# Masking keys in a decoder's cross attention: bf16 mask products on TensorE against null-key copies made in the context

**Profiler page.** One profiled execution on the slowest core, in us unless ns is written; L12 is line 12 of the kernel. 1 busy time (PEld: TensorE's weight loads), 2 busy tenths in 40 slices (PEclk: granted clock), 3 DMA queues, 4 the chain that ended last, 5 costly groups with the idle time before them and its releaser, 6 DMA issues.

```text
span 1265.1 us, 28403 instructions
## 1 busy us (share of the span) xinstructions
PE 1143.2 (90%) x9795; PEld 973.7 (77%) x9795; DVE 948.8 (75%) x2176; ACT 712.7 (56%) x1127; POOL 735.5 (58%) x817
## 2 busy tenths in 40 slices
PE   6999999999999999999999999999983599999910
PEld 4788888888888888888888888888873488887810
DVE  3668787878778787878787787878775277777747
ACT  4666756666666666666766666666652133333317
POOL 4344475646565565746474655556464367777756
PEclk8999999999999999999999999999996699999965
DMA  7660210101010010101010100000000223332348
GB/s 225 237 181 26 73 42 13 41 15 35 17 31 25 23 37 10 38 14 39 17 35 17 31 25 23 29 18 21 8 24 28 66 78 101 90 95 82 94 133 284
DMA packets 62187, 76.61 MB, mean 61 GB/s; under 512 B 8539, under 2 KB 44388, under 8 KB 62145
## 3 DMA queue, kind: packets, MB, share of 16 engines
q1 hardware_dynamic: 52928, 59.06, 15.0%
q0 software_dynamic: 9216, 17.01, 4.1%
HBM read 35.73 MB, written 42.39 MB: 62 GB/s over the span
## 4 chain that ended last, share of the span: by engine, by line
PE 63%; DVE 13%; issue 11%; POOL 7%; ACT 2%; DMA 2%; POOLq 0%; DVEq 0%; SPq 0%; ACTq 0%
PE ps_work L1277 8%; PE ps_turned L1161 8%; PE ps_values L1263 7%; PE ps_scores L1249 6%; POOL result_rows L616 6%; PE ps_values L1165 3%; PE ps_work L1165 3%; PE ps_values L1166 2%; PE ps_values L1167 2%; PE ps_turned L1165 2%; PE ps_work L1166 2%; PE ps_work L1167 2%; PE ps_scores L1244 2%; PE ps_turned L1166 2%; PE ps_turned L1167 2%
## 5 line engine op out<-in xcount | busy, mean ns | idle before, releaser
L526 POOL TENSOR_TENSOR P<-P,rec 128x968 f32<-128x968 f32 x128 | 231.2, 1806 | 171.1 <-DVE rec L930 169.8
L918 DVE TENSOR_REDUCE top<-ps_scores 128x8 f32<-128x968 f32 x128 | 147.8, 1155 | 76.0 <-PE ps_scores L1249 72.5
L616 POOL DMA_INDIRECT result_rows<-kT,qT x160 | 158.1, 988 | 73.5 <-issue 48.9
L692 ACT ACTIVATE P<-shifted,rn 128x968 f32<-128x968 f32 x128 | 140.8, 1100 | 88.1 <-DVE shifted L921 87.9
L532 POOL DMA_INDIRECT routed_rows<-routed,slot x120 | 124.3, 1036 | 89.6 <-DVE slot L973 56.2
L928 DVE TENSOR_REDUCE total<-P 128x8 f32<-128x968 f32 x128 | 147.9, 1156 | 31.2 <-ACT P L692 27.8
L921 DVE TENSOR_TENSOR shifted<-ps_scores,top 128x968 f32<-128x968 f32 x128 | 149.3, 1166 | 5.5
L1263 PE MATMUL ps_values<-PT,V 121*64 121x128 f32 x2048 | 144.3, 281 | 3.8 <-ACT PT L644 3.5
L1161 PE MATMUL ps_turned<-ident,P 128*121 128x128 f32 x1024 | 143.8, 283 | 2.0 <-POOL P L526 1.8
L644 ACT ACTIVATE PT<-ps_turned 121x1024 f32<-121x1024 f32 x128 | 130.3, 1018 | 19.2 <-PE ps_turned L1161 15.8
L1161 PEld LDWEIGHTS ps_turned<-ident,P 128*121 128x121 f32 x1024 | 121.6, 183 | 23.1 <-issue 18.5
(11 more groups left out here) (213 smaller groups left out, 2393.2 us busy)
## 6 DMA issues: line engine op xcount, KB each, us to landing
routed_rows<-unused SPq DMA_DIRECT2D x20, 524.0 KB, 6.8
qT<-routed_rows SPq DMA_DIRECT2D x40, 262.0 KB, 2.7
qT<-result_rows SPq DMA_DIRECT2D x16, 512.0 KB, 4.6
xT<-in_xT_dram SPq DMA_DIRECT2D x16, 256.0 KB, 2.6
x_raw<-in_x_dram SPq DMA_DIRECT2D x16, 256.0 KB, 2.7
result_rows<-zeros SPq DMA_DIRECT2D x8, 512.0 KB, 6.5
result_rows<-x SPq DMA_DIRECT2D x16, 256.0 KB, 2.3
out_dram<-P SPq DMA_DIRECT2D x16, 256.0 KB, 3.3
```

The source lines that it names most:

```text
L526: pool.tensor_tensor(part, part, rec[half][:].unsqueeze(2).broadcast_to([T, HH, KEYS]), ALU.mult).then_inc(s["probs_normed"], 1)
L616: pool.indirect_dma_start(out=ys_d, out_offset=bass.IndirectOffsetOnAxis(ap=xg[u % RING][:, r, D:D + 1].bitcast(I32), axis=0), in_=yg[u % ...
L692: nc.scalar.activation(P[k % 2][:, HH * half:HH * (half + 1), :].rearrange("p h j -> p (h j)"), shifted[half][:].rearrange("p b h j -> p ( ...
L918: chain.link(v.tensor_reduce(top[:], scores, AX_X, ALU.max))
```

**Starting point.**

| what | value |
|---|---|
| median time | 1268.31 us |
| the profiled execution's own time | 1266.95 us |
| its span | 1265.1 us |
| TensorE matmul busy | 1143.2 us (90%) |
| VectorE busy | 948.8 us (75%) |
| GpSimd busy | 735.5 us (58%) |
| ScalarE busy | 712.7 us (56%) |

**Reference program.**

```python
q, k, v = to_heads(q), to_heads(k), to_heads(v)          # k, v = split(context @ Wkv)
k = concatenate([null_k, k]); v = concatenate([null_v, v])
sim = einsum('bhid,bhjd->bhij', q * s, k * s)
sim = where(pad(mask, one True for the null key), sim, -max)
attn = softmax(sim); out = einsum('bhij,bhjd->bhid', attn, v)
```

**Modification.** The context gets a 97th row. A valid key has its 96 features and 0 there; a masked key has zeros and 1. The key weights get the null key as their 97th row, so a masked key projects to the null key and its value to zero. The null key itself is column 120 of this context, no longer a copy. VectorE builds the masked context from the mask (loaded for each group, broadcast to 128 partitions) and counts the valid keys; the sum of probabilities is corrected by the count of hidden keys times the null key's probability. GpSimd splits the masked context instead of the loaded one. The selector and the mask products are gone.

```diff
-                mask_scores(k)
                 for i in range(HB):
                     score(k, 0, i)
...
-                              kT[...], start=False, stop=(i == HB - 1))
+                              kT[...], start=True, stop=True)
...
-                        mm3(bank(i)[:, 0:GB * S2], (wk_hi[:, at], wk_lo[:, at]),
+                        mm3(bank(i)[:, 0:GB * KEYS], (wk_hi[:, at], wk_lo[:, at]),
...
+            def mask_ctx(g):
+                dve.wait_ge(s["ctx_in"], g * 32 + 32)
+                wait(dve, s["ctxT_split"], g)
+                v.scalar_tensor_tensor(ctx_valid[:, :, 0:S2], mask_u8[:C + 1], less[:, 0:1], ctxT[:],
+                                       ALU.add, ALU.mult).then_inc(s["ctx_masked"], 1)
+                v.tensor_reduce(valid[:], mask_u8[:], AX_X, ALU.add).then_inc(s["valid_set"], 1)
+
+            dve.wait_ge(s["consts_ctx"], 1)
+            mask_ctx(0)
             dve.wait_ge(s["setup_qk"], 1)
...
+            def count_hidden(g):
+                dve.wait_ge(s["valid_set"], g + 1)
+                chain.link(v.tensor_scalar(hidden[:], valid[:], -float(S2), None, ALU.add))
...
-            def sum_probs(m, par, half):
+            def sum_probs(m, par, half, b):
                 dve.wait_ge(s["probs_done"], m)
                 part = P[par][:, HH * half:HH * (half + 1), :]
                 chain.link(v.tensor_reduce(total[half][:], part, AX_X, ALU.add))
+                chain.link(v.scalar_tensor_tensor(total[half][:], part[:, :, S2], hidden[:, b:b + 1], total[half][:],
+                                                  ALU.mult, ALU.add))
                 wait(dve, s["probs_normed"], m - 2)
                 v.reciprocal(rec[half][:], total[half][:]).then_inc(s["totals_done"], 1)
...
+                    if k == 0 and c:
+                        count_hidden(g)
...
                     if k == 2 and more(g):
                         self_residual(g + 1)
+                        mask_ctx(g + 1)
...
-                        pool.wait_ge(s["scores_done"], 2 * GB * (g + 1))
-                        select(g + 1)
                         self_scale(g + 1)
```

More of the change, by code:

```diff
@@ L125, in decoder @@
         unused = sb("unused", [128, FILL_ROWS // 128, DW])
[L126 to L129, removed]
+        less = sb("less", [C + 1, 1])
         wqk = sb("wqk", [D, D])
@@ L132, in decoder @@
         wq_hi, wq_lo = sb("wq_hi", [D, H * E], F32R), sb("wq_lo", [D, H * E], F32R)
-        wk_hi, wk_lo = sb("wk_hi", [C, H * E], F32R), sb("wk_lo", [C, H * E], F32R)
+        wk_hi, wk_lo = sb("wk_hi", [C + 1, H * E], F32R), sb("wk_lo", [C + 1, H * E], F32R)
         wv_hi, wv_lo = sb("wv_hi", [C, H * E], F32R), sb("wv_lo", [C, H * E], F32R)
@@ L138, in decoder @@
         wgT = sb("wgT", [D, X])
-        mask_u8 = sb("mask_u8", [128, S2], U8)
-        mask_f = sb("mask_f", [128, S2])
+        mask_u8 = sb("mask_u8", [128, GB, S2], U8)
+        valid, hidden = sb("valid", [128, GB]), sb("hidden", [128, GB])
         w1_all = sb("w1_all", [D, X, 2 * FI])
@@ L158, in decoder @@
         x1T_hi, x1T_lo = sb("x1T_hi", [D, GB, T], F32R), sb("x1T_lo", [D, GB, T], F32R)
-        ctxT = sb("ctxT", [C, GB, S2])
-        ctxT_hi, ctxT_lo = sb("ctxT_hi", [C, GB, S2], F32R), sb("ctxT_lo", [C, GB, S2], F32R)
+        ctxT = sb("ctxT", [C + 1, GB, S2])
+        ctx_valid = sb("ctx_valid", [C + 1, GB, KEYS])
+        ctxT_hi, ctxT_lo = sb("ctxT_hi", [C + 1, GB, KEYS], F32R), sb("ctxT_lo", [C + 1, GB, KEYS], F32R)
         qT = sb("qT", [128, HP, GB, T])
@@ L196, in decoder @@
         s = {}
-        for name in """self_in small_in causal_set wq_in wk_in wv_in wout_in ffn_in mask_in ident_set unused_set rows_set token_no zero_set consts setup_qk setup_done
-                       mask_set mask_lower null_set wq_scaled wq_his wq_split wk_his wk_split wv_split ctx_hi_set sel_set
+        for name in """self_in small_in causal_set wq_in wk_in wv_in wout_in ffn_in ident_set unused_set rows_set token_no zero_set consts setup_qk setup_done
+                       wq_scaled wq_his wq_split wk_his wk_split wv_split ctx_masked ctx_hi_set valid_set consts_ctx
                        x_in xT_in ctx_in xs_filled ys_filled x2_saved scattered
@@ L215, in decoder @@
             wqT_a, wkT_a = eb("wqT_a", [D, D]), eb("wkT_a", [D, D])
-            wq_f, wk_f, wv_f = eb("wq_f", [D, H * E]), eb("wk_f", [C, H * E]), eb("wv_f", [C, H * E])
+            wq_f, wk_f, wv_f = eb("wq_f", [D, H * E]), eb("wk_f", [C + 1, H * E]), eb("wv_f", [C, H * E])
         xgT_hi, xgT_lo = sb("xgT_hi", [D, SG], F32R), sb("xgT_lo", [D, SG], F32R)
@@ L309, in _ @@
             sp.dma_start(wv_self[:], wv_s).then_inc(s["self_in"], 16)
-            sp.dma_start(ctxT[:].rearrange("p b j -> p (b j)"), ctxT_in[0]).then_inc(s["ctx_in"], 16)
-            sp.dma_start(wk_f[:], wkv[:, 0:H * E]).then_inc(s["wk_in"], 16)
+            sp.dma_start(ctxT[:C].rearrange("p b j -> p (b j)"), ctxT_in[0]).then_inc(s["ctx_in"], 16)
+            sp.dma_start(mask_u8[:].rearrange("p b j -> p (b j)"),
+                         mask[0:GB].rearrange("(o b) j -> o (b j)", o=1).broadcast_to([128, GB * S2])).then_inc(s["ctx_in"], 16)
+            sp.dma_start(wk_f[:C], wkv[:, 0:H * E]).then_inc(s["wk_in"], 16)
+            sp.dma_start(wk_f[C:C + 1].rearrange("o (h e) -> o h e", h=H),
+                         null_kv[0:1, :].unsqueeze(1).broadcast_to([1, H, E])).then_inc(s["wk_in"], 16)
             sp.dma_start(g_col[:], g_norm.rearrange("(d o) -> d o", o=1)).then_inc(s["wq_in"], 16)
@@ L314, in _ @@
             sp.dma_start(x_raw[:], x[0:GB].rearrange("b t d -> t b d")).then_inc(s["x_in"], 16)
-            for half in range(2):
-                sp.dma_start(mask_u8[B * half:B * (half + 1), :], mask).then_inc(s["mask_in"], 16)
-                sp.dma_start(null_k[E * half:E * (half + 1), :], null_kv[0].rearrange("(e o) -> e o", o=1)).then_inc(s["mask_in"], 16)
             sp.dma_start(wv_f[:], wkv[:, H * E:2 * H * E]).then_inc(s["wv_in"], 16)
@@ L353, in load_ctx @@
                 sp.wait_ge(s["ctxT_split"], g)
-                sp.dma_start(ctxT[:].rearrange("p b j -> p (b j)"), flat_of(ctxT_in, g)).then_inc(s["ctx_in"], 16)
+                sp.wait_ge(s["valid_set"], g)
+                sp.dma_start(ctxT[:C].rearrange("p b j -> p (b j)"), flat_of(ctxT_in, g)).then_inc(s["ctx_in"], 16)
+                part = mask[g * GB:(g + 1) * GB] if isinstance(g, int) else mask[bass.ds(g * GB, GB)]
+                sp.dma_start(mask_u8[:].rearrange("p b j -> p (b j)"),
+                             part.rearrange("(o b) j -> o (b j)", o=1).broadcast_to([128, GB * S2])).then_inc(s["ctx_in"], 16)
             load_ctx(1)
@@ L453, in split_ctx @@
             def split_ctx(g):
-                pool.wait_ge(s["ctx_in"], g * 16 + 16)
+                pool.wait_ge(s["ctx_masked"], g + 1)
                 alone(pool)
-                pool.tensor_copy(ctxT_hi[:], ctxT[:]).then_inc(s["ctx_hi_set"], 1)
+                pool.tensor_copy(ctxT_hi[:], ctx_valid[:]).then_inc(s["ctx_hi_set"], 1)
                 pool.wait_ge(s["ctx_hi_set"], g + 1)
                 alone(pool)
[L460 to L466, removed]
+                pool.tensor_tensor(ctxT_lo[:], ctx_valid[:], ctxT_hi[:].bitcast(F32), ALU.subtract).then_inc(s["ctxT_split"], 1)
             chain.link(pool.memset(causal[:], 0.0))
@@ L471, in _ @@
             chain.link(pool.memset(neg_half[:], -0.5))
[L472 to L476, removed]
+            chain.link(pool.memset(less[:C], 0.0))
+            chain.link(pool.memset(less[C:C + 1], -1.0))
+            chain.link(pool.memset(ctxT[C:C + 1], -1.0))
+            chain.link(pool.memset(ctx_valid[:C, :, S2:KEYS], 0.0))
+            pool.memset(ctx_valid[C:C + 1, :, S2:KEYS], 1.0).then_inc(s["consts_ctx"], 1)
+            pool.wait_ge(s["consts_ctx"], 1)
             chain.link(pool.memset(zeros[:], 0.0))
@@ L480, in _ @@
             split_ctx(0)
-            select(0)
             for t in (before, ones_b):
@@ L671, in keep_kq @@
                     if i < HP:
-                        copy(kT[:, i, :, 0:S2], bank(i)[:, 0:GB * S2].rearrange("p (b j) -> p b j", b=GB)).then_inc(s["a_kept"], 1)
+                        copy(kT[:, i].rearrange("p b j -> p (b j)"), bank(i)[:, 0:GB * KEYS]).then_inc(s["a_kept"], 1)
                     else:
                         copy(qT[:, i - HP].rearrange("p b t -> p (b t)"), bank(i)).then_inc(s["a_kept"], 1)
-            act.wait_ge(s["wk_in"], 16)
+            act.wait_ge(s["wk_in"], 16 * 2)
             copy(wk_hi[:], wk_f[:]).then_inc(s["wk_his"], 1)
@@ L895, in _ @@
             v.tensor_tensor(wq_lo[:], wq_f[:], wq_hi[:].bitcast(F32), ALU.subtract).then_inc(s["wq_split"], 1)
[L896 to L899, removed]
             self_residual(0)
@@ L1021, in group @@
                     if p:
-                        sum_probs(cnt, (k + 1) % 2, 1)
+                        sum_probs(cnt, (k + 1) % 2, 1, (k - 1) % GB)
+                    if k == 0 and c:
```

(15 more changed lines are left out.)

**Forecast.** VectorE was taken to bound the stretch before x1's turn, so TensorE's saving becomes waiting: 1268.3 us plus 16 (15 from groups growing about 1 us each, about 1 at the start) gives 1284 us, range 1262 to 1301 us.

**After the run.** New time over old: 1.0432, so slower.

| | before | after |
|---|---|---|
| median time | 1268.6 us (4 runs) | 1320.71 us (4 runs, 1318.13 to 1332.97) |
| ratio | | 1.0432, 95% interval 1.0367 to 1.0496 |
| span of the profiled run | 1265.1 us | 1318.6 us |
| first maximum of the last group | 901.81 us | 955.01 us |
| one group, first maximum to first maximum | 58.1 us | 60.7 us |

What follows compares the result with a forecast made beforehand.

Steps and rivals of the forecast that it cites:

- Direction: Whole kernel: the changed kernel gets slower, chance 0.7; the same 0.1, faster 0.2.
- the main mechanism: Attention groups, first maximum to x1's turn: VectorE takes over the stretch, TensorE's saving turns into waiting at that turn.
- TensorE's saving: Score halves: dropping two mask products from each of 128 gives TensorE back about 28 us, 1.8 us a group.
- The masking ahead of the first group: Start, ahead of the first query-key setup: masking on VectorE adds about 1 us.
- the growth of a group: Each of 16 attention groups: about 1 us longer, 15 us over the kernel.
- the masking and the count: Once per group on VectorE: two operations on 480 columns, 1.2 us together, priced by a 0.69 us reduction over 512.
- the absorption: VectorE's stretch before x1's turn: small waits and the first score's 0.22 us absorb perhaps 1.6 us of 2.6 us.
- strongest other way: Whole kernel: VectorE has more slack, TensorE stays the limit and gets all 28 us, 1241 us; faster overall given 0.2.

**Why the prediction was wrong.**

**The main cause.** The change takes work off TensorE and gives VectorE about 3.0 us more in each group, in the stretch between the group's first maximum of the scores and the normalised x1, which TensorE must turn (transpose) before the next group's projections. VectorE sets the time of that turn: the stretch grew from 43.1 to 45.6 us, the rest of the group stayed at 15.1 us. When the correction of the sum was left out and the masking moved to the group's head, where VectorE waits about 3 us for scores, with TensorE's side of the change untouched, the kernel took 1261.91 us instead of 1320.71 us, 0.4% under the kernel before. A lowered clock of TensorE added some 12 to 15 us.

**Direction and the main mechanism: right.** The prediction said that VectorE runs nearly back to back in front of the turn, that TensorE's saving becomes a wait there, and that the kernel gets slower. The trace after shows that wait, 1.5 us a group against none listed before. The masking ahead of the first group was put at 1 us, and the first group's first maximum came 1.5 us later; how much of that is the masking's own was not tried.

**The step that failed: the growth of a group.** It was put at about 1 us, 2.6 us of new VectorE work less 1.6 us that small waits and an earlier first score would absorb, and it measured 2.5 us. The new work was 3.0 us: the masking and the count had been priced at 1.2 us together, from a reduction over 512 columns, and take 1.65 us, the masking alone 1.01 us. The larger error was the absorption, 0.5 us instead of 1.6 us, a term for which the prediction named no waits. Most of VectorE's waits in the stretch could not take in the new work. The largest one for TensorE, 1.26 us for the combined output in the group's first sequence, is 1.25 us after: no new VectorE work stands between the group's first maximum and that wait. Another of 1.17 us, between subtraction and sum through ScalarE's exponential, is as long after, since that exponential itself starts only after VectorE's subtraction. Only two small waits shrank: one of 0.17 us went, and one of 0.37 us fell to 0.12 us. 2.4 us in each of 15 groups is 36.6 us, where 15 us were forecast.

**The step that was missing: TensorE's clock.** The sum held no term for it. In the changed kernel TensorE, relieved of the products and made to wait, fell to half its clock four times in the attention stage (granted clock 0.50 for 6.8 to 10.2 us), each time over the key projections behind the waiting turn, and the four groups lost 15.1 us. With products of zeros put back the falls went and the kernel took 1308.69 us, though TensorE had more to do. With either half of VectorE's extra work out of the stretch (1281.7 us without the correction, 1283.1 us with the masking moved) they went as well, which is why each half is worth nearly 40 us alone and both together 59 us, not 77.

**TensorE's saving: put too high.** The mask products were priced at 0.22 us for each of 128 score halves, 28 us, by the start of the scores behind them. Without them the scores take 1.09 us where products and scores took 1.20 us, 14 us in all. The kernel before, without the products and with nothing in their place, took 1256.43 us, 10.3 us less. So VectorE alone did not limit the kernel before: about two thirds of TensorE's small saving came through as long as VectorE's work did not grow. This did not decide the sign, but it left less to be gained than the prediction's strongest other way supposed, in which TensorE stays the limit and the kernel ends at 1241 us.

**The range,** 1262 to 1301 us, failed on the absorption and the clock together: without the 15 us of clock the time would have been about 1306 us by subtraction, and with 1.6 us a group absorbed as forecast about 17 us lower again.

**What to carry to other kernels.**

Before moving work from one engine to another, look for the stretch in which the receiver runs back to back in front of something that the giver needs, and count only the work that lands there; here the masking and the count made a group 1.55 us longer inside the stretch than at the head, where VectorE waits for scores anyway. Count a wait of the receiver as slack only if the new work runs between the receiver's last instruction that the awaited result depends on and the wait itself. And look at TensorE's granted clock after relieving it: here TensorE went from 695 to 662 us busy in 700 us, and its clock fell four times, which cost 15 us on top of the waits.

**What the runs showed of the hardware that was not expected.**

- In the changed kernel TensorE's clock fell to half (1.2 of 2.4 GHz) at 383.5 us for 10.2 us, with no listed wait of TensorE between 200 and 900 us longer than 1.5 us. In the group at 463 us, with the same wait of 1.49 us in front of the turn, TensorE was busy 42.2 of 45.6 us and the clock stayed whole. What makes the difference between these groups was not tried. The Trainium skill's page "TensorE: Matmul & The Clock Gate", Part 1, describes a gate set by how busy TensorE has recently been, with these two levels; the granted clock at every moment of the traces here is 0.50 or 1.00, which agrees.
- The masking on VectorE took 0.72 us alone at the start, 1.01 us on average between 200 and 900 us beside a copy of 0.52 us on GpSimd, and, moved to the group's head, 2.23 us on average in the same span beside GpSimd's product of 1.80 us; at 500 us it started 0.09 us after the product's start and ended 0.5 us after its end. The Trainium skill's page "SBUF — State Buffer", section "SBUF: two separate sides", says that a VectorE operation with two inputs in that memory and a GpSimd operation that reads it shut each other out for a whole instruction. The 2.23 us, with the end behind the product's, agree with that.
- A correction over 128x8 elements takes 0.227 us, more than a reciprocal of the same size (0.203 us), and puts off the reciprocal behind it by 0.26 us: 128 of them are 29 us of VectorE's busy time for about a thousand elements each.
